# One full-precision transpose per mixed tile, split into high and low parts behind it

**Trace summary.** The page is one execution under the profiler, slowest core; times in us unless marked ns, Lnnn a source line. Parts: engine busy times, 40 slices in busy tenths (PEclk is TensorE's granted clock), DMA queues, the critical chain, the costliest instruction groups (busy, mean ns, idle before and its releaser), DMA issues.

```text
span 866.8 us, 14272 instructions
## 1 busy us (share of the span) xinstructions
PE 755.6 (87%) x3066; PEld 521.2 (60%) x3066; DVE 703.0 (81%) x3157; ACT 246.5 (28%) x468; POOL 424.7 (49%) x546
## 2 busy tenths in 40 slices
PE   5888989028999999869999999699999879999993
PEld 3763457027757857557568585585686438657751
DVE  7899999999997999889979998799979996812013
ACT  2251336013313425323133163220332023223300
POOL 3123364267049707591298055932890459457005
PEclk9998989557999999979998999889989969999998
DMA  8211041000030200030221000300010002001001
GB/s 249 92 42 57 0 152 67 0 0 1 2 110 26 62 2 2 0 98 0 63 71 61 1 0 0 99 1 12 27 57 6 1 1 99 0 13 37 0 1 48
DMA packets 20201, 33.81 MB, mean 39 GB/s; under 512 B 3976, under 2 KB 5128, under 8 KB 20128
## 3 DMA queue, kind: packets, MB, share of 16 engines
q1 hardware_dynamic: 20128, 33.06, 11.7%
HBM read 24.66 MB, written 8.39 MB: 38 GB/s over the span
## 4 chain that ended last, share of the span: by engine, by line
PE 42%; DVE 35%; issue 16%; POOL 2%; DVEq 2%; ACT 1%; DMA 0%; POOLq 0%; ACTq 0%
PE sb L529 16%; PE ub L529 15%; DVE x L1109 9%; PE rb L529 9%; DVE uv L1138 5%; DVE red L1137 4%; DVE uv L1133 3%; DVE red L1131 3%; DVE kt L1129 2%; PE tb L529 2%; DVEq L1145 2%; DVE kt L1135 1%; DVE bst L1215 1%; DVE z L1213 1%; DVE lz L1083 1%
## 5 line engine op out<-in xcount | busy, mean ns | idle before, releaser
L529 PE MATMUL sb<-dn,rT 128*128 128x512 f32 x512 | 234.3, 604 | 0.0
L1109 DVE SCALAR_TENSOR_TENSOR x<-h,coef,x 128x128 f32<-128x128 f32 x384 | 164.9, 474 | 5.5 <-issue 4.8
L358 POOL TENSOR_TENSOR held<-none 128x1 f32<-128x1 f32 x84 | 20.8, 248 | 297.7 <-DVE mv L1218 230.2
L529 PEld LDWEIGHTS sb<-dn,rT 128*128 128x128 f32 x512 | 96.8, 192 | 101.1 <-issue 98.6
L529 PE MATMUL ub<-x1T_hi,w_hi 128*128 128x512 f32 x256 | 79.0, 434 | 19.3 <-ACT rT L883 13.5
L1137 DVE TENSOR_REDUCE red<-kt 128x16 f32<-128x64 f32 (+1 forms) x356 | 82.3, 267 | 2.5 <-DVE red L1137 0.9
L883 ACT ACTIVATE rT<-ub 128x512 f32<-128x512 f32 x64 | 38.2, 597 | 137.7 <-PE ub L529 137.6
L1213 DVE TENSOR_TENSOR z<-sb,rts 128x512 f32<-128x512 f32 x32 | 21.5, 671 | 67.8 <-issue 44.5
L529 PE MATMUL ub<-x1T_hi,w_lo 128*128 128x512 f32 x256 | 75.7, 421 | 0.0
L529 PE MATMUL ub<-plus,x1T_lo 128*128 128x128 f32 x128 | 30.2, 364 | 50.2 <-ACT x1T_lo L756 26.1
L529 PE MATMUL ub<-x1T_lo,w_hi 128*128 128x512 f32 x256 | 73.1, 410 | 0.0
(11 more groups left out here) (194 smaller groups left out, 1418.7 us busy)
## 6 DMA issues: line engine op xcount, KB each, us to landing
xin<-in_x_dram SPq DMA_DIRECT2D x32, 256.0 KB, 4.4
x<-in_x_dram SPq DMA_DIRECT2D x32, 256.0 KB, 2.7
out_dram<-x SPq DMA_DIRECT2D x32, 256.0 KB, 2.0
dn<-in_L_ffn_up_w_dram SPq DMA_DIRECT2D x1, 2048.0 KB, 10.2
dn<-in_L_ffn_down_w_dram SPq DMA_DIRECT2D x1, 2048.0 KB, 10.0
h<-in_L_cond_weight_dram SPq DMA_DIRECT2D x1, 1024.0 KB, 9.4
z<-in_L_ffn_fc_w_dram SPq DMA_DIRECT2D x2, 512.0 KB, 8.2
rT<-in_L_cond_weights_dram SPq DMA_DIRECT2D x4, 64.0 KB, 4.9
```

What stands on the lines that cost most here:

```text
L529: return nc.tensor.matmul(o, lhsT=l, rhs=r, start=start, stop=stop)
L1109: v.scalar_tensor_tensor(xs, src, c, xs, ALU.mult, ALU.add).then_inc(mix, 1)
```

**Starting point.**

| what | value |
|---|---|
| time, median of 3 runs | 870.4 us (867.53 to 872.3) |
| profiled execution, its own time | 868.55 us |
| its span in the profile | 866.8 us |
| TensorE products / weight loads, busy | 755.6 us (87%) / 521.2 us (60%) |
| VectorE, busy | 703.0 us (81%) |
| ScalarE, busy | 246.5 us (28%) |
| GpSimd, busy | 424.7 us (49%) |
| chain that ended last | TensorE 42%, VectorE 35%, issue 16%, GpSimd 2% |

**Reference program.**

```python
x = x + L0_ffn(L0_cond(x, weights, cond))      # layer 0: condition, Sinkhorn mixing of 4 streams
# layer 1
y = x @ w_eff.T                                 # folded into the weights below
logits = y @ gate_w
routing_weights, _ = top_k(logits, 2)
h = relu(y @ up_w) ** 2
shared_out = h @ down_w
routed_out = ((y @ fc1_w @ expert_w) * sum(routing_weights)) @ fc2_w
x = x + layernorm(shared_out + routed_out)
```

**Patch.** TensorE now transposes the mixed tile `x1` itself, once, in full precision, into one of two PSUM banks in turn. ScalarE copies the bank twice: rounded into the high part, and in full precision into `hT`, a buffer that layer 0 also uses. GpSimd subtracts the high part from that copy to make the low part. The rounding and subtraction on the row tile, the rounded identity and the semaphore `hi_ok` go. The order of the calls in GpSimd's queue (`low_rows`, `low_row`) is not changed.

```diff
             def low_row(q, t):
-                pool.wait_ge(hi_ok, QT * q + t + 1)
+                n = QT * q + t
+                pool.wait_ge(X_ev, n + 1)
                 s = slice(t % GT * P, t % GT * P + P)
-                pool.tensor_tensor(x1rows[1][:, :, s], x1[:, t, :].rearrange("p (k n) -> p k n", k=KC),
-                                   x1rows[0][:, :, s], ALU.subtract).then_inc(lo_ok, 1)
+                pool.tensor_tensor(x1T[1][:, :, s], hT[:, t % 2, :, :], x1T[0][:, :, s],
+                                   ALU.subtract).then_inc(lo_ok, 1)
...
             def rows(q, g, j):
-                n = 2 * (QT * q + g * GT + j)
+                n = QT * q + g * GT + j
                 if j == 0:
                     pe.wait_ge(U_ev, 2 + NG * IC * q + g * IC)
-                for part in range(2):
-                    pe.wait_ge((hi_ok, lo_ok)[part], QT * q + g * GT + j + 1)
-                    if not isinstance(n, int) or n:
-                        pe.wait_ge(X_ev, n + part - 1)
-                    for k in range(KC):
-                        i = mm(UB[part][:, k * P:(k + 1) * P], x1rows[part][:, k, j * P:(j + 1) * P], plus[:, :], True, True)
-                    i.then_inc(X_ps, 1)
+                pe.wait_ge(mixed, n + 1)
+                pe.wait_ge(mixed3, n + 1)
+                if j > 1:
+                    pe.wait_ge(X_ev, n - 1)
+                for k in range(KC):
+                    i = nc.tensor.transpose(UB[j % 2][:, k * P:(k + 1) * P], x1[:, g * GT + j, k * P:(k + 1) * P],
+                                            ident[:, :])
+                i.then_inc(X_ps, 1)
...
                     if c == 0:
-                        pe.wait_ge(X_ev, 2 * (QT * q + (g + 1) * GT) - 1)
+                        pe.wait_ge(X_ev, QT * q + (g + 1) * GT)
...
                         if c == 0 and x == 1:
-                            pe.wait_ge(X_ev, 2 * (QT * q + (g + 1) * GT))
+                            pe.wait_ge(lo_ok, QT * q + (g + 1) * GT)
...
-            def high_row(q, t):
-
-                act.wait_ge(mixed, QT * q + t + 1)
-                act.wait_ge(mixed3, QT * q + t + 1)
-                s = slice(t % GT * P, t % GT * P + P)
-                copy(x1rows[0][:, :, s], x1[:, t, :].rearrange("p (k n) -> p k n", k=KC)).then_inc(hi_ok, 1)
...
             def parts(q, g, j):
 
-                for part in range(2):
-                    act.wait_ge(X_ps, 2 * (QT * q + g * GT + j) + 2)
-                    copy(x1T[part][:, :, j * P:(j + 1) * P],
-                         UB[part][:, :].rearrange("p (k n) -> p k n", k=KC)).then_inc(X_ev, 1)
...
+                n = QT * q + g * GT + j
+                act.wait_ge(X_ps, n + 1)
+                rows = UB[j % 2][:, :].rearrange("p (k n) -> p k n", k=KC)
+                s = slice(j * P, (j + 1) * P)
+                copy(x1T[0][:, :, s], rows)
+                if j > 1:
+                    act.wait_ge(lo_ok, n - 1)
+                copy(hT[:, j % 2, :, :], rows).then_inc(X_ev, 1)
```

More of the change, by code:

```diff
@@ L89, in adaln_ffn @@
         ident = sb("ident", [P, P])
-        plus = sb("plus", [P, P], F32R)
         ones = sb("ones", [P, P])
@@ L114, in adaln_ffn @@
         lnr = sb("lnr", [P, 2, 2])
-        x1rows = [x1T[1], x1T[0]]
         wsel = rT[:, :, :].rearrange("p a b -> p (a b)").rearrange("p (g c d) -> p g c d", g=GB, c=T)
@@ L199, in adaln_ffn @@
         X_ps, X_ev = sem("X_ps"), sem("X_ev")
-        hi_ok, lo_ok = sem("hi_ok"), sem("lo_ok")
+        lo_ok = sem("lo_ok")
         h_ok = sem("h_ok")
@@ L763, in _ @@
             nc.scalar.preload_act_table_set("natural_log_exp_and_others")
-            copy(plus[:, :], ident[:, :])
             nc.scalar.activation(gsig[:, 1:2], ones[:, 0:1], ACT.Copy).then_inc(U_ev, 2)
@@ L805, in layer0, with parts_of @@
                 copy(lgr[:, :, :], lgp).then_inc(lg_rd, 1)
-            def high_row(q, t):
-                act.wait_ge(mixed, QT * q + t + 1)
-                act.wait_ge(mixed3, QT * q + t + 1)
-                s = slice(t % GT * P, t % GT * P + P)
-                copy(x1rows[0][:, :, s], x1[:, t, :].rearrange("p (k n) -> p k n", k=KC)).then_inc(hi_ok, 1)
-            def high_rows(q, g):
-                for t in range(g * GT, (g + 1) * GT):
-                    high_row(q, t)
-            def parts(q, g, j):
-                for part in range(2):
-                    act.wait_ge(X_ps, 2 * (QT * q + g * GT + j) + 2)
-                    copy(x1T[part][:, :, j * P:(j + 1) * P],
-                         UB[part][:, :].rearrange("p (k n) -> p k n", k=KC)).then_inc(X_ev, 1)
-            def high_rows_and_parts(q, g):
+            def parts(q, g, j):
+                n = QT * q + g * GT + j
[6 more added lines that the diff above has]
+                copy(hT[:, j % 2, :, :], rows).then_inc(X_ev, 1)
+            def parts_of(q, g):
                 for j in range(GT):
[L828 to L831, removed]
+                    parts(q, g, j)
             def branch_T(ring, n):
@@ L902, in quarter @@
                     if g == 0:
-                        high_rows(q, 1)
-                        for j in range(GT):
-                            parts(q, 1, j)
+                        parts_of(q, 1)
+                if more:
+                    parts_of(q + 1, 0)
                 if prepares:
-                    high_rows(q + 1, 0)
-                    for j in range(GT):
-                        parts(q + 1, 0, j)
                     sink_first(q + 2)
-                elif more:
-                    high_rows_and_parts(q + 1, 0)
-            high_rows_and_parts(0, 0)
+            parts_of(0, 0)
             sink_first(1)
```

**Outcome.** Run time went up by 4.0%.

The changed kernel takes 905.6 us (median of four runs, 903.34 to 908.32) where the kernel before took 871.35 us beside it: a ratio of 1.0401, 95% interval 1.0355 to 1.0447. It is slower by 34 us. The profiled execution took 906.06 us, its span is 904.4 us, 37.6 us more than the span before.

What follows compares the result with a forecast made beforehand. The prediction took TensorE to bound the kernel where the change acts, VectorE right behind, with GpSimd's unchanged order the larger matter. Terms 27 + 3.6 - 2.6 = 28 us gave 898 us; it forecast 897 us, between 886 and 904.

Steps and rivals of the forecast that it cites:

- Four full-precision transposes cost TensorE 0.4 us a row instead of 0.84, against 0.5 us more for a second copy: 1.2 us gained a group.: At a group's start: cheaper transposes save TensorE 1.7 us per four rows, a second copy costs 0.5, net 1.2 us gained.
- GpSimd stands about 10 us longer in the middle of each of three quarters, VectorE then some 9 us each, 27 us in all.: Three quarters with branch input: GpSimd's subtractions wait 10.3 us longer, tile 2's deviation comes late, VectorE stops; 27 us lost.
- At the three ends of quarters the last row costs 1.2 us each, 3.6 us.: At three quarter ends: last row's transpose, two copies and subtraction precede GpSimd serving VectorE; 1.2 us more each, 3.6 us.
- The start and the last quarter, which has no branch input, give back 1.3 us each.: At the start and in the last quarter, where no branch input follows: about 1.3 us gained each, 2.6 us subtracted.
- the predicted loss of 28 us: Whole kernel: 27 us in the middles plus 3.6 at quarter ends less 2.6 given back, 28 us slower.

**Why the prediction of 897 us was wrong in size and right in its main cause.**

The main cause of the 34 us is that GpSimd's in-order queue kept its order while its subtractions came to depend on TensorE. Everything queued behind them waits, and VectorE with it, because its normalisations need the small deviations (0.55 us each) that GpSimd computes there. With that wait alone added to the old kernel, old transposes and all, it took 902.2 us against 869.7; with the subtractions moved in the queue at both places, the middle and the first two ends of quarters, and no operation changed, the new kernel took 860.4 us, 1.0% below the old. The two moves gave back 45.2 us, more than the 34 us that the change had cost.

- *Four full-precision transposes cost TensorE 0.4 us a row instead of 0.84, against 0.5 us more for a second copy: 1.2 us gained a group.* Right. The row took 0.45 us, the idle time ahead of the up-projection rose from 0.76 to 1.25 us, and the time from the first to the second group's up-projection fell from 71.28 to 69.80 us.
- *GpSimd stands about 10 us longer in the middle of each of three quarters, VectorE then some 9 us each, 27 us in all.* Right. VectorE's stops ahead of tile 2's normalisation, which had none before, were 8.3, 8.1 and 10.4 us, and the three stretches that hold them grew by 6.35 (a faster start of 3.3 us within it), 9.64 and 9.27 us. With the subtractions moved there alone, behind part of the branch input, the stops vanished and the time fell to 872.9 us. The Trainium skill, "PSUM — Partial Sum Buffer", "Engine vs sequencer instructions", says that GpSimd's queue is strictly first in, first out; the trace agrees, the additions of 1.3 us behind the subtractions, which needed nothing from them, moved from 261.47 to 267.93 us.
- *At the three ends of quarters the last row costs 1.2 us each, 3.6 us.* This is the step that failed: 6.45, 5.25 and about 0.4 us, 12.1 in all. The term counted the operations of the last row alone, as if a row were transposed as soon as its tile is mixed. It is transposed when TensorE's own queue comes to it, between the down-projections of the last tile, and at the first two ends, where TensorE does layer 0's work of a later quarter first, that is late: VectorE had mixed all four tiles by 363.0 us, the rows ran from 364.9 to 371.9 us. At the third end, which has no such work, the first row went at 730.8 us, between the mixings, and little was lost (0.4 us up to VectorE's next routing). Before, the subtraction read the row tile and waited for no transpose: the last began at 360.2 us, 0.9 us after VectorE's mixing, where now it is 10.1 us. The deviation of tile 6 stands behind the last subtraction, as it did before, and VectorE's stop ahead of its normalisation went from 3.7 to 12.8 us. With the subtractions moved behind that deviation alone, the stop was 0.98 us and 15.0 us came back.
- Why the two ends lost that much splits in two. With the subtractions moved in the middle alone, the ends still lost 4.1 and 4.2 us: that is the queue order at the ends by itself. The other 2.4 and 1.1 us came back with the middle's stop, which also held VectorE's routing back and had TensorE wait up to 7.8 us at the gate, so that it came still later to the rows: at the first end it began them 1.8 us after VectorE's last mixing, and 0.5 us ahead of it once that stop was gone.
- *The start and the last quarter, which has no branch input, give back 1.3 us each.* Half right. The start gave 3.3 us (the first up-projection at 196.93 instead of 200.25 us). From VectorE's last scaling of mixing coefficients to the end it took 0.6 us more, not less (182.47 instead of 181.83). The queue order ate the saving there too: VectorE stopped 6.2 us for the deviation of tile 2 in that quarter as well, where before it did not stop. With the subtractions moved in the middle that stretch was 179.85 us, and with only a wait added to the old kernel 184.45.

Of the 9.6 us by which the predicted loss of 28 us fell short of the 37.6 us between the two profiled executions, the ends account for 8.5. The other terms missed by 1.6 (middles), 2.0 the other way (start) and 1.6 us (last quarter), which nearly cancel; that is luck.

**What to carry to other kernels.**

When an operation's input moves from an early buffer to a late one, look at what stands behind that operation in its engine's queue and who waits for that; the old place was right for the old input only. Date the new input by where its producer stands in the producer's own queue, not by when the data could be ready. A queue with little busy time (GpSimd at 49%) can still set the end through a chain of small results, here a deviation of 0.55 us.

**What the runs showed of the hardware.**

VectorE was slower beside GpSimd than alone. The normalisation on VectorE takes 0.54 us by itself and 1.48 us when it starts with GpSimd's multiplication, as after the change at 378.46 us:

```profile
378.39 1.27 POOL L416 TENSOR_TENSOR z<-z,gammab 128x512 f32<-128x512 f32 x1
378.46 1.48 DVE L1208 TENSOR_SCALAR z<-z,mv,lnr 128x512 f32<-128x512 f32 x1 [12.82 <-issue]
```

The Trainium skill, "SBUF — State Buffer", "SBUF: two separate sides", says that the two engines share one pair of ports, which a VectorE operation in a two-port mode or an operation of GpSimd takes as an exclusive lock, held for the whole instruction by whoever came first; the trace agrees, the operation grew by 0.94 us beside one of 1.27 us that began first, and ended 0.28 us after it. Which mode it ran in, no run shows. The change may have helped at one place by this: from the last scaling of the mixing coefficients to the first normalisation behind the mixing VectorE took 28.4 us at the first end of a quarter before, with three subtractions running beside the mixing, and 25.7 us after, with none. In the trace before, twelve mixing operations took 5.94 us beside the subtractions and 3.24 us for the tile ahead of it. That the subtractions caused the difference was not tested.

TensorE paid for its wait at the gate with its clock. Stretches of 298 to 306, 306 to 312 and 312 to 318 us after the change (busy time of each engine, granted clock, DMA):

```profile
298.00:306.00 8.00, 0.90 (x4) 0.39 (x3) 8.00 (x58) 1.23 (x2) 7.39 (x6) 0.73 0.33 99
306.00:312.00 6.00, 5.38 (x13) 4.23 (x14) 5.63 (x44) 0.00 (x0) 0.00 (x0) 0.51 0.01 1
312.00:318.00 6.00, 6.00 (x16) 2.65 (x15) 5.76 (x41) 0.69 (x1) 0.00 (x0) 1.00 0.00 1
```

After 7.72 us of idling the granted clock stood at 0.51, the 1.2 GHz level, and three sets of four routed products took some 1.7 to 1.9 us each where before they took 0.9 to 1.0; then it was back at full speed.
